# Split query and key parts copied inside SBUF, one 16-partition transfer per slot, instead of through a spill in memory

**Profiler page.** How to read it: one execution, slowest core, us unless ns; L and a number is a source line. 1 busy time by engine, 2 the same in 40 slices (tenths; PEclk the granted TensorE clock), 3 DMA queues, 4 the chain that set the end, 5 groups by cost and what they waited for, 6 DMA issues and landing times. The chain is left out here.

```text
span 765.9 us, 15792 instructions
## 1 busy us (share of the span) xinstructions
PE 683.5 (89%) x5488; PEld 462.5 (60%) x5504; DVE 580.9 (76%) x1193; ACT 426.5 (56%) x865; POOL 340.7 (44%) x301
## 2 busy tenths in 40 slices
PE   4598789999999999999999999999999998967683
PEld 3354557576766766676757676676666665543342
DVE  4544687788989797979888897979797978574623
ACT  2135267675747575756667584747575756534040
POOL 1026463644537281827264553728182827352001
PEclk9679899999999999999999999999999999998675
DMA  4353545453555546463634354453646351606000
GB/s 143 84 132 63 135 91 136 87 123 75 129 111 112 133 91 140 101 129 84 145 84 126 84 133 105 112 133 78 142 88 139 71 130 39 131 8 134 7 14 27
DMA packets 68095, 77.18 MB, mean 101 GB/s; under 512 B 8113, under 2 KB 63153, under 8 KB 63409
## 3 DMA queue, kind: packets, MB, share of 16 engines
q1 hardware_dynamic: 68016, 76.18, 44.2%
HBM read 52.56 MB, written 23.07 MB: 99 GB/s over the span
## 5 line engine op out<-in xcount | busy, mean ns | idle before, releaser
L848 DVE TENSOR_REDUCE peakX<-work 128x2 f32<-128x512 f32 x256 | 161.1, 681 | 15.1 <-PE work L444 13.8
L712 ACT ACTIVATE ptX<-score 128x512 f32<-128x512 f32 x256 | 135.3, 615 | 10.0 <-PE score L481 9.9
L704 ACT ACTIVATE ptS<-score 128x512 f32<-128x512 f32 x192 | 100.3, 606 | 21.4 <-PE score L467 20.8
L1059 POOL TENSOR_SCALAR_AFFINE_SELECT ptS<-ptS 128x512 f32<-128x512 f32 (+1 forms) x96 | 83.6, 906 | 35.6 <-ACT ptS L704 35.6
L1090 POOL TENSOR_SCALAR ve<-mv 128x2 f32<-128x2 f32 x48 | 11.5, 241 | 192.2 <-DVE mv L944 192.1
L444 PE MATMUL work<-kaX,qaX 96*128 96x256 bf16 x512 | 86.0, 276 | 9.7 <-DMA qaX<-spill_qX 7.2
L834 DVE TENSOR_REDUCE peakS<-work 128x2 f32<-128x512 f32 x128 | 82.5, 683 | 16.0 <-PE work L425 14.6
L481 PE MATMUL score<-qaX,kaX 98*128 98x256 bf16 x512 | 84.7, 285 | 9.6 <-DMA qaX<-negX 8.3
L1072 POOL TENSOR_TENSOR q_rsq<-q_msq,halfpow 128x32 f32<-128x32 f32 x16 | 90.8, 5674 | 2.6 <-POOL q_msq L1067 0.4
L1072 POOL TENSOR_TENSOR k_rsq<-k_msq,halfpow 128x32 f32<-128x32 f32 x16 | 87.0, 5435 | 2.3
L444 PEld LDWEIGHTS work<-kaX,qaX 96*128 96x128 bf16 x512 | 48.4, 99 | 44.9 <-DMA qaX<-spill_qX 11.1
(11 more groups left out here) (117 smaller groups left out, 1328.4 us busy)
## 6 DMA issues: line engine op xcount, KB each, us to landing
kaX<-spill_kX SPq DMA_DIRECT2D x32, 256.0 KB, 4.7
spill_qS<-partS SPq DMA_DIRECT2D x16, 384.0 KB, 3.7
qaS<-spill_qS SPq DMA_DIRECT2D x16, 384.0 KB, 4.6
spill_kX<-k_parts SPq DMA_DIRECT2D x16, 384.0 KB, 2.7
spill_qX<-q_parts SPq DMA_DIRECT2D x16, 384.0 KB, 2.7
qaX<-spill_qX SPq DMA_DIRECT2D x16, 384.0 KB, 7.1
xT<-in_xT SPq DMA_DIRECT2D x16, 256.0 KB, 3.0
ctxT<-in_ctxT SPq DMA_DIRECT2D x16, 256.0 KB, 2.7
```

The lines of the kernel that those rows point to most:

```text
L704: act.activation(dst.rearrange("p h q -> p (h q)"), score_of(b, "S", c)[:, :], ACT.Exp, scale=SCALE)\
L712: act.activation(ptX[:, kt, h:h + 2, :].rearrange("p h q -> p (h q)"), score_of(b, "X", c)[:, :], ACT.Exp, scale=SCALE).then_inc(signal["e ...
L848: dve.tensor_reduce(top[:, t, h:h + 2], w[:, :].rearrange("p (h k) -> p h k", h=2), AX.X, ALU.max).then_inc(w.drained, 1)
L1059: pool.affine_select(out=pt, in_=pt, compare_op=ALU.is_ge, fill=0.0, base=0, pattern=[[0, heads], [1, P]], channel_multiplier=-1).then_inc ...
```

**Old kernel.**

| | before |
|---|---|
| median of 3 runs | 769.04 us |
| profiled execution, its time | 767.9 us |
| profiled execution, its span | 765.9 us |
| TensorE (PE) busy | 683.5 us, 89% |
| VectorE (DVE) busy | 580.9 us, 76% |
| ScalarE (ACT) busy | 426.5 us, 56% |
| GpSimd (POOL) busy | 340.7 us, 44% |
| DMA queue q1 | 68016 packets, 76.18 MB, 44.2% of 16 engines |
| mean granted TensorE clock | 0.951 |

**Task.**

```python
# x = layernorm(x + self_attn(x)); x = layernorm(x + cross_attn(x, ctx)); x = layernorm(x + ffn(x))
q = qkv[..., :D].reshape(Bv, Tv, H, HEAD_D).transpose(0, 2, 1, 3)     # self: 16 query heads,
k, v = qkv[..., D:D + HEAD_D], qkv[..., D + HEAD_D:]                  # one key and value head
...
q = _rmsnorm(q, q_gamma); k = _rmsnorm(k, k_gamma)                    # cross: 16 heads of each
attn = jax.nn.softmax(jnp.einsum('bhld,bhmd->bhlm', q, k) / np.sqrt(hd), axis=-1)
out = jnp.einsum('bhlm,bhmd->bhld', attn, v)
```

**Change tried.** The spill is gone. Each part of each tensor is sent from its tile to each of its slots with one transfer of 128 KB, inside SBUF, as soon as that part is made: six transfers for each tensor, 18 for each batch. So that 16 neighbouring destination partitions take 128 source partitions in plain order, the columns of the query and key weights are laid out on the host as (half, feature, head of the half), with head = 2 x head of the half + half. The part tiles become pairs, used by even and odd batches. With that layout one gamma column serves both halves, so `kX` and `kXRest` are one instruction each where they were two; the sum of squares reads with a stride; the normalising multiply writes in its source's order. The fills of `kaX` and `vaX` with ones move from VectorE to GpSimd, and TensorE waits for the constants where it uses them instead of at its start. All five turn lists are new.

```diff
-Q_RUNS = ((0, 0, 3), (3, 0, 2), (5, 0, 1))
-K_RUNS = ((0, 0, 1), (1, 0, 1), (2, 0, 2), (4, 1, 2))
+Q_SLOTS = ((0, 3, 5), (1, 4), (2,))
+K_SLOTS = ((0, 1, 2), (3, 4), (5,))
...
     "SP": """
-loadR@4 mX@6 loadX qSspill@2 weights:0@3 kXspill@5 qXspill@5 kXstack@5 qXstack@5 mS@3 store@8 loadC@3 qSstack@2
-weights:1@3
+weights:1@4 kXstack:1@5 kXstack:2@5 qXstack:0@5 mS@3 qXstack:1@5 qXstack:2@5 qSstack:0@2 qSstack:1@2 qSstack:2@2 mX@5
+loadC@3 loadX weights:0@3 loadR@3 store@7 kXstack:0@4
...
-        partS = sb("partS", [P, PARTS, DC, T], BF16)
+        partS = [sb(f"partS{j}", [P, PARTS, DC, T], BF16) for j in range(2)]
...
-            def spilling(tag, parts):
-                def emit(b, k):
-                    sp.wait_ge(signal[tag + "_low"], done(b, tag + "_low"))
...
-            def stacking(tag, runs, dst, scores):
-                def emit(b, k):
+            def stacking(tag, parts, slots, dst, scores):
+
+                def emit(b, part):
                     if b >= 1:
                         sp.wait_ge(signal[scores], done(b - 1, scores))
-                    sp.wait_ge(signal[tag + "_spilled"], done(b, tag + "_spilled"))
-                    src = spill[tag].rearrange("a c (e h) t -> (a c e) h t", h=H)
-                    for slot, part, n in runs:
-                        sp.dma_start(dst[slot * HD:(slot + n) * HD, :, :], src[part * HD:(part + n) * HD, :, :])\
+                    ready = tag + ("_high", "_mid", "_low")[part]
+                    sp.wait_ge(signal[ready], done(b, ready))
+                    for slot in slots[part]:
+                        sp.dma_start(dst[slot * HD:(slot + 1) * HD, :, :],
+                                     parts[b % 2][:, part, :, :].rearrange("p c t -> p (c t)"))\
                             .then_inc(signal[tag + "_stacked"], 16)
...
-            pe.wait_ge(const_set, 7)
-            pe.wait_ge(ones_set, 6)
             pe.wait_ge(wa_in, 32)
...
-                for c in range(DC):
-                    act.activation(partX["k"][:, 0, c, :], w[:, c * T:(c + 1) * T], ACT.Copy, scale=gamma[:, c:c + 1])\
-                        .then_inc(signal["kX_high"], 1)
+                act.activation(partX["k"][b % 2][:, 0, :, :], w[:, :].rearrange("p (c t) -> p c t", c=DC), ACT.Copy,
+                               scale=gamma[:, :]).then_inc(signal["kX_high"], 1)
...
-            dve.memset(kaX[QK_ROWS:ROWS, :, :].rearrange("p h t -> p (h t)"), 1.0).then_inc(ones_set, 1)
-            dve.memset(vaX[:, :, :, :].rearrange("p t h d -> p (t h d)"), 1.0).then_inc(ones_set, 1)
...
-                    dve.tensor_reduce(ss[n][:, :], squares[n][:, :, :].rearrange("p t (h d) -> p (t h) d", d=HD), AX.X,
+                    dve.tensor_reduce(ss[n][:, :].rearrange("p (a h) -> p a h", h=HC), squares[n][:, :, :].rearrange("p t (c d h) -> p (t c) h d", c=DC, d=HD), AX.X,
                                       ALU.add).then_inc(signal[n + "_ss"], 1)
...
+            pool.memset(kaX[QK_ROWS:ROWS, :, :].rearrange("p h t -> p (h t)"), 1.0).then_inc(const_set, 1)
+            pool.wait_ge(const_set, 10)
+            pool.memset(vaX[:, :, :, :].rearrange("p t h d -> p (t h d)"), 1.0).then_inc(const_set, 1)
...
+    def halves(w):
+
+        return w.reshape(D, HC, DC, HD).transpose(0, 2, 3, 1).reshape(D, D)
...
-        "w_q": w_attn[:, :D].reshape(D, H, HD).transpose(0, 2, 1).reshape(D, D),
+        "w_q": halves(w_attn[:, :D]),
```

More of the change, by code:

```diff
@@ L39 @@
     "SP": """
-loadR@4 mX@6 loadX qSspill@2 weights:0@3 kXspill@5 qXspill@5 kXstack@5 qXstack@5 mS@3 store@8 loadC@3 qSstack@2
-weights:1@3
+weights:1@4 kXstack:1@5 kXstack:2@5 qXstack:0@5 mS@3 qXstack:1@5 qXstack:2@5 qSstack:0@2 qSstack:1@2 qSstack:2@2 mX@5
+loadC@3 loadX weights:0@3 loadR@3 store@7 kXstack:0@4
 """,
     "PE": """
-maxS:7@2 maxS:8@2 x2T@6 qkX:13@5 qkX:14@5 qkX:15@5 maxS:9@2 maxS:10@2 t3S@3 maxS:11@2 ffn@6 qS pvX:1@5 mS@2 kv:0@3
-t1X:0@5 t1X:1@5 kv:1@3 maxX:0@4 qkS:0@2 maxX:1@4 t2X@5 maxX:2@4 maxX:3@4 qkS:1@2 qkS:2@2 maxX:4@4 maxX:5@4 t3X@5
@@ L46 @@
[L46 to L49, removed]
+qkX:10@5 qkX:11@5 maxS:7@2 qkX:12@5 qkX:13@5 maxS:8@2 qkX:14@5 qkX:15@5 x2T@6 pvX:0@5 t1S:1@3 maxS:9@2 maxS:10@2 qX@4
@@ new lines @@
+maxS:11@2 ffn@6 t2S@3 qS mS@2 t3S@3 pvX:1@5 kv:0@3 t1X:0@5 qkS:0@2 qkS:1@2 t1X:1@5 qkS:2@2 kv:1@3 qkS:3@2 maxX:0@4
+maxX:1@4 qkS:4@2 qkS:5@2 maxX:2@4 qkS:6@2 maxX:3@4 t2X@5 qkS:7@2 maxX:4@4 qkS:8@2 qkS:9@2 maxX:5@4 maxX:6@4 qkS:10@2
+maxX:7@4 t3X@5 qkS:11@2 maxX:8@4 maxX:9@4 maxX:10@4 maxX:11@4 pvS:0@2 x1T@3 maxX:12@4 maxX:13@4 maxX:14@4 maxX:15@4
+q@3 mX@4 pvS:1@2 vT@1 kvS kX@3 t1S:0@2 qkX:0@4 qkX:1@4 maxS:0@1 qkX:2@4 maxS:1@1 qkX:3@4 maxS:2@1 qkX:4@4 maxS:3@1
+qkX:5@4 qkX:6@4 qkX:7@4 maxS:4@1 qkX:8@4 maxS:5@1 qkX:9@4 maxS:6@1
@@ L50 @@
 """,
     "ACT": """
[L52 to L55, removed]
+expX:14@5 qX@4 t2S@3 qMid@1 qXMid@4 expX:15@5 otX:0@5 qS mS@2 otX:1@5 expS:0@2 kMid@1 kv:0@3 expS:1@2 expS:2@2 kv:1@3
@@ L56 @@
+expS:3@2 expS:4@2 expS:5@2 expS:6@2 expS:7@2 t2X@5 kSq@3 expS:8@2 expS:9@2 expS:10@2 expS:11@2 otS:0@2 x1T@3 mX@4 q@3
+otS:1@2 qSq@3 vS@1 kX@3 kvT expX:0@4 expX:1@4 expX:2@4 expX:3@4 expX:4@4 expX:5@4 expX:6@4 expX:7@4 expX:8@4 expX:9@4
+expX:10@4 expX:11@4 expX:12@4 x2T@5 kXMid@3 expX:13@4 kHigh
 """,
     "DVE": """
-maxX:4@5 maxX:5@5 sum2@6 maxX:6@5 ln1@4 maxX:7@5 maxX:8@5 maxX:9@5 maxX:10@5 maxX:11@5 maxX:12@5 kN@4 maxX:13@5
-maxX:14@5 maxX:15@5 qSum@4 mX@5 kLow@2 stats2@6 qLow@1 kXRest@4 aggr2@6 maxS:0@2 maxS:1@2 maxS:2@2 maxS:3@2 t1S:0@3
@@ L60 @@
-qN@4 ln2@6 kXLow@4 maxS:4@2 qXRest@4 t1S:1@3 maxS:5@2 qXLow@4 maxS:6@2 maxS:7@2 maxS:8@2 maxS:9@2 aggr3@7 maxS:10@2
-ln3@7 sum1@3 setGamma@2 fBias@6 maxS:11@2 stats1@3 kRest@1 mS@2 qRest aggr1@3 setFfn@4 fClip@6 fSum@6 t1X:0@5 t1X:1@5
-stats3@6 maxX:0@4 maxX:1@4 maxX:2@4 kSum@3 maxX:3@4
+qXLow@5 stats3@7 aggr3@7 sum1@4 stats1@4 aggr1@4 t1X:0@6 t1X:1@6 maxX:0@5 maxX:1@5 maxX:2@5 maxX:3@5 maxX:4@5 maxX:5@5
+maxX:6@5 kSum@4 maxX:7@5 sum2@6 maxX:8@5 ln1@4 maxX:9@5 maxX:10@5 maxX:11@5 maxX:12@5 maxX:13@5 maxX:14@5 maxX:15@5
@@ L63 @@
+mX@5 kN@4 stats2@6 qSum@4 kLow@2 aggr2@6 kXRest@4 t1S:0@3 maxS:0@2 maxS:1@2 ln3@7 maxS:2@2 maxS:3@2 ln2@6 maxS:4@2
+maxS:5@2 qN@4 maxS:6@2 maxS:7@2 maxS:8@2 t1S:1@3 maxS:9@2 kXLow@4 maxS:10@2 qXRest@4 maxS:11@2 fBias@6 setFfn@4
+fClip@6 kRest@1 mS@2 qLow@1 fSum@6 qRest setGamma@3
 """,
     "POOL": """
-vX:1@2 rstd1@1 rsK@1 mask:0 mask:1 mask:2 mask:3 mask:4 mask:5 rsQ@1 rstd2@3 rstd3@4 vX:0@1
+mask:3@1 rstd1@2 mask:4@1 mask:5@1 rsK@2 rstd2@4 rsQ@2 vX:0@2 rstd3@4 vX:1@2 mask:0 mask:1 mask:2
 """,
@@ L105 @@
     "qS_high": 1, "qS_mid": 1, "qS_low": 1, "kS_high": 1, "kS_mid": 1, "kS_rest": 1, "kS_low": 1,
-    "qS_spilled": 16, "kX_spilled": 16, "qX_spilled": 16,
-    "qS_stacked": 16 * len(Q_RUNS), "qX_stacked": 16 * len(Q_RUNS), "kX_stacked": 16 * len(K_RUNS),
+    "qS_stacked": 16 * SLOTS, "qX_stacked": 16 * SLOTS, "kX_stacked": 16 * SLOTS,
     "maxS_high": 1, "maxX_high": 1, "maxS_stacked": 32, "maxX_stacked": 32,
@@ L113 @@
     "q_sq": 1, "q_ss": 1, "q_ms": 1, "q_rs": 1, "q_norm": 1,
-    "kX_high": DC, "kX_rest": DC - 1, "kX_mid": 1, "kX_low": 1, "qX_high": 1, "qX_mid": 1, "qX_low": 1,
+    "kX_high": 1, "kX_mid": 1, "kX_low": 1, "qX_high": 1, "qX_mid": 1, "qX_low": 1,
     "ln1_stats": 2, "ln1_aggr": 2, "ln1_var": 1, "ln1_rstd": 1, "x1": 2,
@@ L124, in decoder_program @@
 def decoder_program(nc, xT_d, x_d, ctxT_d, w_q, w_kv, w_proj, wq, wkv, wproj, q_gamma, k_gamma, ffn_wT, ffn_scale,
-                    ffn_bias, out, spill):
+                    ffn_bias, out):
     es = ExitStack()
@@ L149, in decoder_program @@
         wfT = sb("wfT", [P, DC, D])
-        qg = sb("qg", [P, DC])
-        kg = sb("kg", [P, DC])
-        gamma = sb("gamma", [P, DC])
+        qg = sb("qg", [P, 1])
+        kg = sb("kg", [P, 1])
+        gamma = sb("gamma", [P, 1])
         kdrop = sb("kdrop", [QK_ROWS, 2])
@@ L180, in decoder_program @@
         midK = sb("midK", [QK_ROWS, T], BF16)
-        kvraw = sb("kvraw", [P, TT, 2 * D])
+        kvraw = sb("kvraw", [P, 2, TT, D])
         qraw = sb("qraw", [P, TT, D])
@@ L188, in decoder_program @@
         restX = {n: sb(n + "_rest", [P, DC, T]) for n in "kq"}
-        partX = {n: sb(n + "_parts", [P, PARTS, DC, T], BF16) for n in "kq"}
+        partX = {n: [sb(f"{n}_parts{j}", [P, PARTS, DC, T], BF16) for j in range(2)] for n in "kq"}
         qaS = sb("qaS", [ROWS, H, T], BF16)
@@ L273, in load_weights @@
                     for dst, src in ((qg, q_gamma), (kg, k_gamma)):
-                        for c in range(DC):
-                            sp.dma_start(dst[:, c:c + 1],
-                                         src[c * HC:(c + 1) * HC].unsqueeze(1).to_broadcast([HC, H]))\
-                                .then_inc(gammas_in, 16)
+                        sp.dma_start(dst[:, :], src.unsqueeze(1).to_broadcast([HD, HC])).then_inc(gammas_in, 16)
                     for dst, src in ((wp, w_proj), (wqx, wq)):
@@ L351, in store @@
                     .then_inc(paired["stored"][b % 2], 16)
```

(91 more changed lines are left out.)

6 lines of the change are left out of this document (removed).

**Predicted.** TensorE was taken to bound the body. Gains of 5 us at the first wait, 4.5 at the last, 1.5 at the start and 1 in the body made 12 us, giving 757 us, between 748 and 768.

**Effect.** The edit cost 0.55% of the run time.

The changed kernel takes 772.99 us, median of 7 runs (772.28 to 775.63), against 769.04 us before: a ratio of 1.0055, 95% interval 1.0037 to 1.0072. It is slower by about 4 us, where 757 us, 12 us less than before, was forecast.

A forecast was written before the change was run, and what follows sets the result against it.

The forecast's parts named there:

- TensorE bounds the body, and fewer bytes on a half-used DMA give it almost nothing: Body: TensorE busy 78.14 of 80 us, matmuls unchanged, DMA half used; 1 us credited for the whole body.
- The memsets moved to GpSimd are worth 1.5 us at the start: Start: 7.4 us wait put down to VectorE's fill of vaX; 1.5 us off, since query weights still hold TensorE.
- High and middle parts leave early, so only the low part's transfer stands behind it: 5 us off the first wait, 4.5 us off the last: Fill and drain: one direct transfer replaces spill write and reload; 5 us off the 8.0 us wait, 4.5 off the 5.6.
- the last wait: Drain: TensorE's 5.6 us wait for the last cross-attention queries, ended by the reload from the spill; 4.5 us to go.
- The new turn lists are worth nothing: All turns: new order priced at nothing, since the lags of TensorE's steps span the same one to six rounds.
- The way to a slower time: 18 transfers into 16 partitions each overlap poorly: Every batch: scores wait 1.5 us in each of 16 batches, 12 us lost, 781 us; slower was given 0.11.

**Why the prediction was wrong.**

The main cause: each slot's 128 KB go into 16 neighbouring partitions, and such transfers follow one another at 1.03 to 1.16 us, where 16 partitions six apart take 0.62 to 0.73 us. With that one thing altered (slots spread over partitions six apart), the changed kernel takes 760.98 us instead of 772.99, or, against the kernel before on the same chip, a ratio of 0.9907 instead of 1.0055, which is about 11 us. So the change with spread slots is a gain, and the place where the slots land turned it into a loss. Which of its other parts bring the gain was not separated: with spread slots and the turn lists of before it took 770.82 us, a ratio of 1.0057.

The forecast was 757 us, 12 us less than before. Point by point:

- *TensorE bounds the body, and fewer bytes on a half-used DMA give it almost nothing.* Right about the bound: TensorE is busy 77.96 us of 80 after and 78.14 before. But ten turns became 2.7 us longer, where 1 us was to be gained in the whole body. Spread slots take back 1.6 of the 2.7 us; where the rest goes was not traced.
- *The memsets moved to GpSimd are worth 1.5 us at the start.* Right: the first projection starts at 5.87 us instead of 7.43, released by the weights' landing.
- *High and middle parts leave early, so only the low part's transfer stands behind it: 5 us off the first wait, 4.5 us off the last.* **This is the step that failed**, for two reasons. First, the transfers queue behind each other. In the fill the low part was ready at 12.9 us, but the six slots landed one by one from 13.8 to 19.0 us, so TensorE's first maxima came at 19.12 instead of 23.29: 4.2 us earlier, 1.6 of which are the earlier start, so this term was worth 2.6 us and not 5. With spread slots they came at 16.98 us after a start at 6.36, which by the same sum makes it 5.2 us. Second, the last wait never held the spill. With a single pair of tiles the slots can be filled only once the scores of the batch before are done, and the spill had landed before its reload was issued (keys at 696.2 us for 698.0, queries at 698.3 for 700.9). What counts is the window from then on, from the first slot transfer to the first maxima: 11.3 us with seven reloads, 15.7 us with twelve direct transfers, 10.6 us with twelve into spread slots. The wait went from 5.59 to 5.26 us, 0.3 us and not 4.5, and even that only because the new list brings TensorE to it 10.4 us into the window instead of 5.7.
- *The new turn lists are worth nothing.* Wrong: with the turn lists of before, the changed kernel took 844.19 us, and TensorE's waits for slots came to 70.8 us where they had been 15.8. With spread slots the old lists still take 9.8 us more than the new ones (770.82 and 760.98 us). The new lists give the window room by other work for TensorE, in the body; in the drain, where that work runs out, the neighbouring slots cost 5.1 us.
- *The way to a slower time: 18 transfers into 16 partitions each overlap poorly.* This was the right mechanism, given a chance of 0.11. Its price, 1.5 us in each of 16 batches, came from no row; the row beside it was the time of one transfer to its landing (3.6 us), where the pace between landings (1.07 us) was wanted. The neighbouring slots cost about 11 us in all and not 24, since the lists hide most of it in the body: 1.6 us in ten turns.

TensorE's first maxima before, after, and after with spread slots:

```profile
23.29 0.61 PE L423 MATMUL work<-kaS,qaS 96*128 96x256 bf16 x2 [8.01 <-DMA qaS<-spill_qS]
```

```profile
19.12 0.58 PE L416 MATMUL work<-kaS,qaS 96*128 96x256 bf16 x2 [5.54 <-DMA qaS<-partS]
```

```profile
16.98 0.38 PE L422 MATMUL work<-kaS,qaS 96*128 96x256 bf16 x2 [2.40 <-DMA qaS<-partS]
```

The row that spoke against the forecast was already in the trace of before: one 128 KB slot of the keys, which the reload wrote to 16 neighbouring partitions, took 3.6 us, while a 128 KB weight into all 128 partitions took 2.8. The forecast used the 3.6 us as the time of one slot and did not set it beside the other.

```profile
wakv<-in_w_kv SPq DMA_DIRECT2D x1, 128.0 KB, 2.8
```

On the cause the Trainium skill, page "SBUF — State Buffer", section "Door 1: The DMA port swizzle (why `[64,N]` ≈ `[32,N]`)", says that DMA bandwidth depends on how many of SBUF's 16 DMA ports the partitions reach. For partitions 0 to 15, which reach four of them, that section of the Trainium skill gives 104 GB/s as measured with 1 MiB. The trace agrees in kind, and is somewhat faster: 128 KB in 1.06 us, one slot to the next, are 124 GB/s. The same page of the Trainium skill, section "Can I just issue two DMAs to hit both halves?", says of two transfers under way at once, to tiles at partitions 0 and 64, that they are carried out one after the other. That fits the slots on neighbouring partitions, which were issued about 0.65 us apart and landed 1.03 to 1.16 us apart, though successive ones lie 16 partitions apart and not 64. That ports are the reason is the account of the Trainium skill; the runs show only that the set of destination partitions decides.

Open: with the turn lists of before and spread slots a body turn still takes 42.6 us, where it took 41.3 before. TensorE then waits for normalised rows of VectorE (8.7 us for `onS`, 6.7 us for `q_normed`; 5.6 and 1.4 us before) and not for slots; why was not followed up. Open too is why the whole change with spread slots gains about 7 us and not the 12 forecast.

**What to carry to other kernels.**

Price a chain of transfers by the pace between their landings into just those partitions, not by the time of one transfer or by the bytes: spreading a slot's rows over the partitions, which costs only a layout on the host and a stride, was worth about 11 us here. Before crediting a removed step, look at what the rest waits for when it starts: a copy that has landed before its target is free is not on the path, as the keys' spill before the last reload here (at 696.21 us, reloaded from 698.03), and what replaces it must fit into the stretch after that read. Turn lists tuned for one set of latencies do not price another: the same transfers gave 844 us with the old lists and 773 us with the new.

**What the runs showed of the hardware.**

The DMA engines' busy share is no measure of bytes: the same 57.31 MB in about the same number of packets took 43.2% of the engines' span into neighbouring partitions and 26.6% into partitions six apart, so part of "busy" goes with the destination and not with the bytes. The source made little difference to the pace: from memory or from SBUF, six slots into neighbours took 8.1 and 8.5 us, and into spread partitions 5.6 us.

A wait can cost TensorE more than its own length. With the turn lists of before, the changed kernel's recorded matmuls (5488) were busy 704.5 us at a mean granted clock of 0.929 with neighbouring slots, and 683.8 us at 0.961 with spread slots, where the long waits for slots are gone. One stretch of both (PE busy is the second figure, the granted clock the third from the end), first with neighbours, then spread:

```profile
120.00:200.00 80.00, 70.90 (x551) 49.00 (x550) 55.21 (x110) 43.90 (x89) 25.97 (x23) 0.94 0.48 64
```

```profile
120.00:200.00 80.00, 77.05 (x654) 52.55 (x652) 65.09 (x129) 49.12 (x100) 41.09 (x32) 1.00 0.30 81
```
